# Tables on GpSimd, a second bank for the last unit, band copies on two queues, and a new order of ramp and drain

## The chip, the cores and the metric

The kernel runs on the eight NeuronCores of one Trainium2 chip. Each core takes two of the sixteen sequences and works alone; no data passes between cores. The time is the device time in microseconds of one execution, that of the slowest core. Each core has TensorE (PE), VectorE (DVE), ScalarE (ACT), GpSimd (POOL) and SyncE (SP), each with its own instruction stream, and semaphores between them. TensorE's clock has two levels here, 1.2 and 2.4 GHz; the granted clock of a stretch is given as a share of the higher.

## What is computed

Per sequence of 256 tokens and 128 features: layer norm, an attention with 16 heads of 8 features, layer norm, residual; then layer norm and six layers of windowed attention and feed-forward, layer norm, residual.

```python
def attn_layer(x, Wqkv, qs, ksc, Wo):
    q, k, v = (sh(q), sh(k), sh(v))          # 16 heads of 64
    q = l2norm(q) * qs
    k = l2norm(k) * ksc
    q = q * cos * scale + rotate_half(q) * sin * scale
    k = k * cos * inv + rotate_half(k) * sin * inv
    out = local_attention(q, k, v)           # windows of 32, each sees itself and the one before
    return out @ Wo
def ffn_layer(x, g, bln, W1, b1, W2, b2):
    xn = (x - mu) / jnp.sqrt(var + 1e-05) * g + bln
    a, gate = jnp.split(xn @ W1 + b1, 2, -1)
    return a * jax.nn.gelu(gate, approximate=False) @ W2 + b2
for i in range(DEPTH):
    x = attn_layer(shift_tokens(x), ...) + x
    x = ffn_layer(shift_tokens(x), ...) + x
```

## The kernel before

The first attention runs over eight items (two sequences by four groups of four heads): projection, scores, row maxima on DVE, which are turned and subtracted, scores again by keys, exponentials on ACT, and the mix with the values. Its functions begin with `a_`; `a_lower` subtracts the turned maxima. The layer norm behind it is done by `centre_seq`, `variance_seq`, `add_normed_seq` (the update of the residual, L1591) and `scale_seq` on DVE and by `seq_power` on POOL.

The six layers run over 24 units (layer, sequence, half of the tokens; unit u is of layer u // 4, and odd units are the second halves). A unit passes through four steps. `project` and `project_v` make queries (side 0), keys (side 1) and values on PE into the four banks `quad`; ACT squares them (`square`), DVE multiplies them with the tables (`cosines`, L1697, and `sines`, L1716), POOL adds the two (`rotate`, L1342), finds the inverse norms (`bound_squares`, `newton`) and scales (`scale_unit`, L1350). `turn_unit` turns them on PE into the turn bank (`turn_ps`), ACT and DVE take them, `scores` writes `wide_ps`, DVE lowers, ACT exponentiates, DVE sums (`row_sums`), POOL normalises (L1356), and DVE turns the probabilities in blocks (`turn_probs`, L1769). SP then copies them into a band (`spread_band`, seven or eight DMAs; L344 to L349), and `mix` multiplies band and values (L714). `unify`, `ff_turn`, `ff_turn_back`, `ff_up` (L780), `ff_down_of` and `turn_output` follow, and all of them but `ff_up` write one bank, `out_ps`.

A table is the rotary table times the scales of the layer, two products of 128x256 per layer (`make_table`, L1674), made on DVE in the first step of a layer.

The order of each engine is written out by hand: `unit_step(step)` in steps 4 to 22 works on units step, step - 1, step - 2 and step - 3 at once; `first_steps` is the ramp before it and `last_steps` the drain behind it. Every engine runs its list in order. `keep_busy(bank, times)` (L383) puts passes over zeros, 128x256 in bfloat16, into PE's list.

## Time and profile before

| | |
|---|---|
| median of 3 runs | 559.4 us (558.94 to 561.57) |
| profiled execution | 562.1 us |
| its spans, core 0 to 7 | 560.3, 555.5, 555.8, 553.5, 560.0, 557.9, 557.2, 557.8 us |
| busy on core 0 | PE 478.8 (85%), DVE 440.3 (79%), ACT 334.2 (60%), POOL 334.6 (60%) us |
| band copies | 180 DMAs on SP's queue, 2.0 us from issue to landing (median) |

The page is of core 0, the slowest. A row of a timeline gives the start, the time, the engine, the line of the kernel, the operation, what it writes and reads, how many instructions are merged in it, and in brackets the engine's idle time ahead of it with the one that ended it. A busy PE may be one at the lower clock; the granted clock is in the rows by stretch.

### The profile page before, as it was taken

Reading aid. Unit: us, or ns where it says so; the run is one execution under the profiler, and the core shown is the slowest. Engines: PE = TensorE matmul, PEld = TensorE weight load, DVE = VectorE, ACT = ScalarE, POOL = GpSimd, SP = SyncE. Lnnn points to the kernel's source line nnn. Section 1 sums busy time; section 2 is a strip of 40 time slices with the busy share of each in tenths; the row PEclk is TensorE's granted clock in tenths of the full one; section 3 lists DMA queues with packets and bytes.
Section 4 is the critical chain, followed back from the end, with each engine's and each line's share of the span. In section 5 each row is a group of like instructions: output and inputs, shape, how many; then the busy total and the mean of one; then the engine's idle time right before and its main releaser. Section 6 shows DMA issues by size and latency. Waiting matters only on the chain. (4 is left out here: it accounts for less than half of the span.)

```text
span 560.3 us, 12825 instructions; the slowest of 8 cores (553.5 to 560.3 us)
## 1 busy us (share of the span) xinstructions
PE 478.8 (85%) x4686; PEld 332.5 (59%) x4686; DVE 440.3 (79%) x690; ACT 334.2 (60%) x574; POOL 334.6 (60%) x396
## 2 busy tenths in 40 slices
PE   4699876868999999899998999989999899986764
PEld 2455432446766667676675676666767577665563
DVE  3657859986888988898889888898889888987612
ACT  2335541625677666766776667756786477664442
POOL 7200226794776776876776677767687577766201
PEclk9859986988999999999999999999999999999985
DMA  6700030011105113051121330311304100110210
GB/s 147 237 2 1 2 122 0 2 34 39 34 6 157 34 44 93 15 157 37 31 87 35 94 102 11 106 34 44 132 20 117 35 20 20 34 39 5 49 34 5
DMA packets 24861, 31.07 MB, mean 55 GB/s; under 512 B 4704, under 2 KB 15712, under 8 KB 24800
## 3 DMA queue, kind: packets, MB, share of 16 engines
q1 hardware_dynamic: 24512, 30.19, 20.0%
q8 instruction: 38, 0.62, 0.5%
q14 instruction: 23, 0.19, 0.1%
q10 hardware_dynamic: 288, 0.07, 0.1%
HBM read 18.18 MB, written 0.26 MB: 33 GB/s over the span
## 5 line engine op out<-in xcount | busy, mean ns | idle before, releaser
L1342 POOL TENSOR_TENSOR area<-area 128x1024 f32<-128x1024 f32 x48 | 113.5, 2365 | 58.5 <-DVE area L1716 44.0
L612 PE MATMUL quad<-w_qkv_sb,shifted 128*128 128x512 f32 x192 | 93.1, 610 | 2.1 <-ACT v_sb L1090 2.1
L1350 POOL TENSOR_TENSOR area<-area,rnorm 128x1024 f32<-128x1024 f32 x48 | 91.3, 1903 | 3.5
L655 PEld LDWEIGHTS rest<-ident_f,area 128*128 128x128 f32 x384 | 44.4, 143 | 43.3 <-issue 29.4
L655 PE MATMUL rest<-ident_f,area 128*128 128x128 f32 x384 | 60.8, 282 | 10.8 <-DVE k_bd L1730 4.5
L714 PE MATMUL rest<-band,v_sb 128*64 128x128 f32 x768 | 59.0, 289 | 5.2 <-DMA band<-probs_t 5.2
L1356 POOL TENSOR_TENSOR area<-area,row_inv 128x1024 f32<-128x1024 f32 x24 | 45.6, 1901 | 28.7 <-DVE row_inv L1761 28.7
L1046 ACT ACTIVATE area<-quad 128x1024 f32<-128x1024 f32 x48 | 49.1, 1023 | 21.5 <-PE quad L612 21.1
L1682 DVE TENSOR_REDUCE sumsq<-area 128x16 f32<-128x1024 f32 x48 | 58.1, 1215 | 3.4 <-ACT area L1046 0.6
L1697 DVE TENSOR_TENSOR area<-quad,table 128x1024 f32<-128x1024 f32 x48 | 58.5, 1218 | 1.5 <-issue 0.4
L1716 DVE TENSOR_TENSOR area<-quad,table 128x1024 f32<-128x1024 f32 x48 | 58.3, 1215 | 0.3 <-ACT area L1046 0.2
L739 PEld LDWEIGHTS rest<-att_t,w_o_sb 128*128 128x128 f32 x384 | 47.7, 197 | 13.4 <-issue 12.1
L1730 DVE COPY k_bd<-rest 64x512 f32<-64x512 f32 x48 | 33.3, 694 | 25.3 <-PE rest L655 25.0
L627 PE MATMUL quad<-w_qkv_sb,shifted 128*128 128x512 f32 x96 | 47.2, 615 | 6.3 <-DVE area L1716 4.8
L686 PE MATMUL rest<-k_bd,area 128*32 128x128 f32 x1536 | 51.9, 276 | 0.0
L739 PE MATMUL rest<-att_t,w_o_sb 128*128 128x128 f32 x384 | 48.7, 282 | 3.4 <-DVE y_xc L1826 2.1
L612 PEld LDWEIGHTS quad<-w_qkv_sb,shifted 128*128 128x128 f32 x192 | 33.8, 196 | 28.6 <-issue 27.6
L780 PE MATMUL quad<-ff_xn,w_sb 128*128 128x128 f32 (+1 forms) x288 | 39.5, 289 | 13.1 <-ACT ff_xn L1124 13.0
L714 PEld LDWEIGHTS rest<-band,v_sb 128*64 128x64 f32 x768 | 43.5, 140 | 9.2 <-DMA band<-probs_t 6.1
L1076 ACT ACTIVATE area<-rest 128x512 f32<-128x512 f32 x48 | 28.6, 595 | 29.7 <-PE rest L655 29.7
L686 PEld LDWEIGHTS rest<-k_bd,area 128*32 128x32 f32 x1536 | 39.0, 110 | 10.9 <-issue 10.9
L780 PEld LDWEIGHTS quad<-ff_xn,w_sb 128*128 128x128 f32 (+1 forms) x288 | 34.1, 184 | 17.7 <-ACT ff_xn L1124 13.3
(141 smaller groups left out, 873.7 us busy)
## 6 DMA issues: line engine op xcount, KB each, us to landing
band<-probs_t SPq DMA_DIRECT2D x180, 64.0 KB, 2.0
w_qkv_sb<-in_w_qkv SPq DMA_DIRECT2D x18, 512.0 KB, 6.7
w_o_sb<-in_w_o SPq DMA_DIRECT2D x6, 512.0 KB, 4.8
w_sb<-in_w SPq DMA_DIRECT2D x6, 341.0 KB, 4.8
w_sb<-in_w SPq DMA_DIRECT2D x6, 192.0 KB, 4.7
scales_sb<-in_scales SPq DMA_DIRECT2D x6, 128.0 KB, 4.7
area<-in_qk_pad SPq DMA_DIRECT2D x1, 512.0 KB, 5.5
resid<-in_x SPq DMA_DIRECT2D x2, 128.0 KB, 4.0
```

The source lines that it names most:

```text
L612: last = mm(unit_ps[side][:, i * CHUNK:(i + 1) * CHUNK], shifted[:, seq, tile * P:(tile + 1) * P], w_qkv_sb[:, layer % 2, at:at + CHUNK], ...
L655: last = mm(turn_ps[:, i * P:(i + 1) * P], rotated[:, u % 2, side, at:at + P], ident_f[:, :], start=True, stop=True, is_transpose=True)
L686: last = mm(wide_ps[w * WINDOW:(w + 1) * WINDOW, pair * P:(pair + 1) * P], q_t[:, u % 2, pair, w * WINDOW:(w + 1) * WINDOW], k_bd[:, seq, ...
L714: last = mm(wide_ps[rows, pair * P:(pair + 1) * P], v_sb[:, SEQS - 1 - seq, tile, feats], band[:, u % 2, 0:TILE_WINDOWS, probs_of], start= ...
L739: last = mm(out_ps[:, :], w_o_sb[:, layer % 2, pair, :], att_t[:, pair, :], start=pair == 0, stop=pair == PAIRS - 1)
L780: last = mm(to[0:rows, k, :], w1_sb[:, layer % 2, first + k * P:first + k * P + rows], ff_xn[:, :], start=True, stop=True)
L1046: av(squares[:, side, :], unit_ps[side], ACT.Square).then_inc(squared[side], 1)
L1342: tt(rotated[:, u % 2, side, :], rotated[:, u % 2, side, :], by_sin[:, side, :], ALU.add)\
L1350: tt(unit, unit, rnorm[:, side, :].unsqueeze(2).broadcast_to([P, HEADS, HEAD_DIM]), ALU.mult)\
L1682: red(sumsq[:, side, :], by_head(squares[:, side, :]), X, ALU.add).then_inc(summed[side], 1)
L1697: tt(by_head(rotated[:, u % 2, side, :]), by_head(unit_ps[side]), table[:, layer % 2, tile, 2 * side, :].unsqueeze(1).broadcast_to([P, HEA ...
L1716: tt(dst, src[:, :, ::-1, :], tab.unsqueeze(1).broadcast_to([P, HEADS, 2, HEAD_DIM // 2]), ALU.mult)\
```

## The change

Eight edits. (1) `make_table` moves from DVE to POOL: layers 0 and 1 in the ramp, each later layer in the last step of the layer before it, ahead of the first rotation. (2) All of unit 23's outputs go to the first 128 columns of the turn bank (`out_of`), and its `unify` no longer waits for unit 22. (3) For units 0, 22 and 23 the half of the band copies that fetches the window before is issued by ACT (`spread_band_before`) and not by SP. (4) PE gets more passes over zeros, each group ahead of a wait, in the first attention, ahead of the first units and in the drain. (5) to (8) The lists `first_steps`, `last_steps` and `a_last_items` of PE, ACT, POOL and DVE get another order.

```diff
+        last_out_ps = turn_ps[:, 0:P]
+        SPLIT_BANDS = (0, UNITS - 2, UNITS - 1)
+        def out_of(unit):
+            return last_out_ps if unit == UNITS - 1 else out_ps
...
             def spread_band(u):
...
+                    if u in SPLIT_BANDS:
+                        continue
...
             def a_project(i):
...
                 if i == 1:
+                    keep_busy(a_keyed_at, 9)
                     pe.wait_ge(a_qk_sb, 1)
...
                 elif i == 2:
+                    keep_busy(a_keyed_at, 8)
                     pe.wait_ge(a_qk_sb, 2)
...
             def a_scores(i):
...
+                    if i == 1 and pair > 0:
+                        keep_busy(a_keyed_at, 4)
...
             def a_turn_max(i):
...
-                keep_busy(a_max_at, 3)
+                keep_busy(a_max_at, 8 if i == 0 else 3)
...
             def a_mix(i, free):
...
+                if i >= A_ITEMS - 2:
+                    pe.wait_ge(a_maxed, 2 * A_ITEMS)
+                    keep_busy(quad, 7 if i == A_ITEMS - 2 else 4)
...
             def project(u, side):
...
+                    if u == 1:
+                        pe.wait_ge(a_exped, 2 * A_ITEMS)
+                        keep_busy(wide_ps, 13)
...
             def project_v(u):
...
+                if u < 2:
+                    pe.wait_ge(a_exped, 2 * A_ITEMS)
+                    keep_busy(wide_ps, 9 + 18 * u)
...
             def mix(u):
...
+                if u == 0:
+                    pe.wait_ge(stream_ready, SEQS)
+                    keep_busy(a_mix_at, 10)
                 pe.wait_ge(band_ready[u % 2], bands_ready(u))
...
             def unify(u):
...
-                if u >= 1:
+                if 1 <= u < UNITS - 1:
                     pe.wait_ge(ff_added, u)
-                if u - 1 >= LAST_UNITS[0]:
-
-                    pe.wait_ge(y_scaled, u - LAST_UNITS[0])
+                    if u - 1 >= LAST_UNITS[0]:
+
+                        pe.wait_ge(y_scaled, u - LAST_UNITS[0])
...
             def ff_turn(u):
...
+                if u >= UNITS - 2:
+                    keep_busy(wide_ps, 7)
...
             def ff_turn_back(u):
...
+                if u >= UNITS - 2:
+                    keep_busy(wide_ps, 12 if u == UNITS - 1 else 2)
...
             def ff_up(u):
...
+                if u == UNITS - 1:
+                    keep_busy(wide_ps, 3)
...
             def ff_down_of(u):
...
+                if u == UNITS - 1:
+                    keep_busy(wide_ps, 7)
...
         def _(pe):
...
             def last_steps():
...
-                unify(20)
                 project(23, 1)
-                ff_turn(20)
                 project(23, 0)
                 turn_unit(22, 0, 0)
+                unify(20)
...
+                turn_unit(23, 0, 1)
                 scores(23, 0)
                 ff_turn_back(21)
-                turn_unit(23, 0, 1)
+                scores(23, 1)
                 ff_up(21)
-                scores(23, 1)
                 ff_down_of(21)
...
                 unify(22)
                 ff_turn(22)
-                project_v(23)
                 ff_turn_back(22)
...
         def _(act):
...
             def a_last_items():
...
                 a_exponentials(7, 0)
-                a_take_out(6)
                 a_exponentials(7, 1)
                 take_normed_seq(0)
+                a_take_out(6)
...
+            def spread_band_before(u):
+                layer, tile, seq = place_of(u)
+                at = u % 2
+                act.wait_ge(probs_turned, u + 1)
...
+                for w in range(TILE_WINDOWS):
+                    src = slice(w * WINDOW, (w + 1) * WINDOW)
+                    if w > 0:
+                        act.dma_start(band[(w - 1) * WINDOW:w * WINDOW, at, w, :], probs_t[src, 0, :])\
+                           .then_inc(band_ready[at], 16)
...
             def first_steps():
...
                 square(3, 1)
-                take_unit(1, 0, 1)
+                spread_band_before(0)
+                exponentials(1)
                 take_unit(2, 1, 1)
-                exponentials(1)
                 take_out(0)
...
             def last_steps():
...
+                spread_band_before(22)
                 ff_affine(21)
...
                 ff_shift(22)
+                spread_band_before(23)
                 ff_affine(22)
-                take_v(23)
                 ff_gelu_of(22)
...
         def _(pool):
...
+            def make_table(layer):
...
+                pool.wait_ge(in_scales[layer % 2], loaded(layer))
...
+                for tile in range(TILES):
+                    tt(table[:, layer % 2, tile, :, :], rope_sb[:, tile, :, :], scales_sb[:, layer % 2, :, :], ALU.mult)\
+                        .then_inc(table_ready, 1)
+            def make_next_table(step):
+                if (step + 1) % LAYER_UNITS == 0 and step + 1 < UNITS:
+                    make_table((step + 1) // LAYER_UNITS)
...
             def unit_step(step):
...
                 scale_unit(step - 1, 0)
+                make_next_table(step)
                 rotate(step, 1)
...
             def first_steps():
...
+                make_table(0)
                 rotate(0, 0)
+                make_table(1)
                 bound_squares(0)
                 add_logarithms(0)
+                seq_power(1, 0)
                 newton(0)
-                seq_power(1, 0)
...
             def last_steps():
...
+                bound_squares(23)
                 ff_deviation(20)
-                rotate(23, 1)
-                bound_squares(23)
                 add_logarithms(23)
                 newton(23)
+                rotate(23, 1)
...
         def _(dve):
...
             def unit_step(step):
...
                 turn_probs(step - 2)
-                make_table(step)
                 cosines(step, 1)
...
             def last_steps():
...
                 row_maxima(23, 0)
-                lower(23, 0)
-                ff_gate(21)
                 row_maxima(23, 1)
                 lower(23, 1)
+                ff_gate(21)
+                lower(23, 0)
...
                 ff_add(22)
-                y_moments(22)
-                add_to_residual(22)
                 add_output(23)
                 ff_moments(23)
+                y_moments(22)
                 ff_scale(23)
+                add_to_residual(22)
```

## Rows read from the trace of the kernel before

**Rows 1.** Cores: span from first to last instruction, mean granted TensorE clock.
```profile
core 0: 560.3 us, clock 0.950
...
core 3: 553.5 us, clock 0.962
```

**Rows 2.** Stretches of core 0: length, busy us (instructions) per engine, granted clock, DMA.
```profile
core 0: us, PE busy (x) PEld busy (x) DVE busy (x) ACT busy (x) POOL busy (x), PEclk, DMA share, GB/s
23.00:40.00 17.00, 16.16 (x92) 9.30 (x90) 9.83 (x20) 5.85 (x7) 0.00 (x0) 0.50 0.14 43
...
67.00:74.00 7.00, 6.50 (x40) 2.75 (x41) 1.90 (x6) 3.46 (x9) 0.40 (x1) 0.53 0.00 1
...
98.00:122.00 24.00, 17.82 (x184) 9.98 (x182) 22.43 (x26) 13.07 (x26) 20.31 (x24) 1.00 0.06 15
...
122.00:129.00 7.00, 5.03 (x38) 4.33 (x39) 2.66 (x5) 1.59 (x3) 6.32 (x4) 0.51 0.08 20
...
163.00:490.00 327.00, 303.59 (x3205) 217.99 (x3203) 283.96 (x422) 226.74 (x395) 233.99 (x270) 1.00 0.23 63
...
542.00:560.00 18.00, 8.94 (x36) 7.25 (x35) 3.58 (x12) 4.51 (x8) 1.56 (x4) 0.59 0.03 8
```

**Rows 3.** Timeline, POOL, steps 16 and 17: start, us, instruction, idle before it.
```profile
370.01 2.36 POOL L1342 TENSOR_TENSOR area<-area 128x1024 f32<-128x1024 f32 x1 [3.21 <-DVE area L1716]
...
387.51 2.37 POOL L1342 TENSOR_TENSOR area<-area 128x1024 f32<-128x1024 f32 x1 [1.95 <-DVE area L1716]
```

**Rows 4.** Timeline, DVE, step 16: the table.
```profile
366.14 1.27 DVE L1674 TENSOR_TENSOR table<-rope_sb,scales_sb 128x256 f32<-128x256 f32 x2
```

**Rows 5.** Timeline, POOL, first layer norm of a sequence.
```profile
60.81 0.61 POOL L1301 TENSOR_TENSOR seq_sq<-area 128x256 f32<-128x256 f32 x1 [43.15 <-DVE area L1575]
```

**Rows 6.** Timeline, PE, first attention and the wait ahead of project_v(1).
```profile
15.39 1.10 PE L422 MATMUL rest<-area 128*128 128x256 f32 x4 [1.48 <-DVE a_qk L1501]
...
31.04 1.04 PE L383 MATMUL rest<-idle_b 128*128 128x256 bf16 x4
...
40.29 0.61 PE L383 MATMUL rest<-idle_b 128*128 128x256 bf16 x4
...
45.74 0.61 PE L383 MATMUL rest<-idle_b 128*128 128x256 bf16 x4
...
93.72 3.75 PE L627 MATMUL quad<-w_qkv_sb,shifted 128*128 128x512 f32 x4 [4.78 <-DVE area L1716]
```

**Rows 7.** Timeline, DVE, ramp.
```profile
63.62 0.61 DVE L1591 SCALAR_TENSOR_TENSOR resid<-area,seq_rstd,resid 128x128 f32<-128x128 f32 x2 [0.72 <-POOL seq_rstd L1262]
...
85.93 4.41 DVE L1591 SCALAR_TENSOR_TENSOR resid<-area,seq_rstd,resid 128x128 f32<-128x128 f32 x2 [0.41 <-POOL seq_rstd L1262]
...
128.62 0.69 DVE L1730 COPY k_bd<-rest 64x512 f32<-64x512 f32 x1 [4.25 <-PE rest L655]
```

**Rows 8.** Timeline, SP's queue: first issue, and band copies of unit 0.
```profile
0.73 0.43 SPq L312 DMA_DIRECT2D resid<-in_x  x1
...
117.97 1.23 SPq L344 DMA_DIRECT2D band<-probs_t  x2
...
121.77 0.59 SPq L346 DMA_DIRECT2D band<-probs_t  x1
```

**Rows 9.** Timeline, ACT: its queue's first issue, and take_out(23).
```profile
0.72 0.44 ACTq L1013 DMA_DIRECT2D area<-in_w_down  x1
...
537.94 1.02 ACT L1105 ACTIVATE att_t<-rest 128x1024 f32<-128x1024 f32 x1 [0.24 <-PE rest L718]
```

**Rows 10.** Timeline, PE: mix(0), and the drain.
```profile
123.85 3.68 PE L714 MATMUL rest<-band,v_sb 128*64 128x128 f32 x32 [3.25 <-DMA band<-probs_t]
...
523.89 1.97 PE L714 MATMUL rest<-band,v_sb 128*64 128x128 f32 x32 [0.64 <-DMA band<-probs_t]
...
533.35 1.60 PE L780 MATMUL quad<-ff_xn,w_sb 128*128 128x128 f32 x12 [0.55 <-ACT ff_xn L1124]
...
541.64 3.53 PE L739 MATMUL rest<-att_t,w_o_sb 128*128 128x128 f32 x16 [2.10 <-DVE y_xc L1826]
...
549.57 2.93 PE L780 MATMUL quad<-ff_xn,w_sb 128*128 128x128 f32 x12 [0.55 <-ACT ff_xn L1124]
```

More of the change, by code:

```diff
@@ L732, in unify @@
                     pe.wait_ge(stream_ready, SEQS)
-                if u >= 1:
+                if 1 <= u < UNITS - 1:
                     pe.wait_ge(ff_added, u)
-                if u - 1 >= LAST_UNITS[0]:
-                    pe.wait_ge(y_scaled, u - LAST_UNITS[0])
+                    if u - 1 >= LAST_UNITS[0]:
+                        pe.wait_ge(y_scaled, u - LAST_UNITS[0])
                 for pair in range(PAIRS):
-                    last = mm(out_ps[:, :], w_o_sb[:, layer % 2, pair, :], att_t[:, pair, :], start=pair == 0,
+                    last = mm(out_of(u)[:, :], w_o_sb[:, layer % 2, pair, :], att_t[:, pair, :], start=pair == 0,
                               stop=pair == PAIRS - 1)
@@ L794, in ff_down_of @@
                     rows = P if k < FF_BLOCKS - 1 else FF_LAST
-                    last = mm(out_ps[:, :], w2_sb[0:rows, layer % 2, k, :], ff_hidden[0:rows, k, :], start=k == 0,
+                    last = mm(out_of(u)[:, :], w2_sb[0:rows, layer % 2, k, :], ff_hidden[0:rows, k, :], start=k == 0,
                               stop=k == FF_BLOCKS - 1)
@@ L803, in turn_output @@
                 pe.wait_ge(ff_added, u + 1)
-                mm(out_ps[:, :], stream[:, seq, tile * P:(tile + 1) * P], ident_f[:, :], start=True, stop=True,
+                mm(out_of(u)[:, :], stream[:, seq, tile * P:(tile + 1) * P], ident_f[:, :], start=True, stop=True,
                    is_transpose=True).then_inc(y_turned, 1)
@@ L1226, in last_steps @@
                 exponentials(22)
+                take_v(23)
                 take_unit(23, 1, 0)
@@ L1336, in newton @@
                 tt(rnorm[:, :, :], a, g, ALU.mult).then_inc(newton_step, 1)
+            def make_table(layer):
+                if layer == 0:
+                    pool.wait_ge(in_const, 16 * CONST_LOADS)
+                pool.wait_ge(in_scales[layer % 2], loaded(layer))
+                if layer >= 2:
+                    for side in range(SIDES):
+                        pool.wait_ge(cos_done[side], (layer - 1) * LAYER_UNITS)
+                        pool.wait_ge(sin_done[side], (layer - 1) * LAYER_UNITS)
+                for tile in range(TILES):
[4 more added lines that the diff above has]
+                    make_table((step + 1) // LAYER_UNITS)
             def rotate(u, side):
@@ L1660, in half_heads @@
                 return ap.rearrange("p (h d) -> p h d", h=CHUNK_HEADS)
-            def make_table(u):
-                layer, at = divmod(u, LAYER_UNITS)
-                if at > 0:
-                    return
-                dve.wait_ge(in_scales[layer % 2], loaded(layer))
-                if layer >= 2:
-                    for side in range(SIDES):
-                        dve.wait_ge(cos_done[side], (layer - 1) * LAYER_UNITS)
-                        dve.wait_ge(sin_done[side], (layer - 1) * LAYER_UNITS)
-                for tile in range(TILES):
-                    tt(table[:, layer % 2, tile, :, :], rope_sb[:, tile, :, :], scales_sb[:, layer % 2, :, :], ALU.mult)\
-                        .then_inc(table_ready, 1)
             def sum_squares(u, side):
@@ L1941, in last_steps @@
                 lower(22, 1)
+                cosines(23, 0)
                 sines(23, 0)
-                cosines(23, 0)
                 ff_gate(20)
```

143 lines of the change are left out of this document (76 added, 67 removed).

## Prediction, made before the changed kernel ran

> **What bounds the kernel now.** I read the cores first [rows 1], then the granted clock stretch by stretch [rows 2], then each stretch's waits on the timelines of the engines. The share of busy time over the whole span is of little use here, since the kernel has three parts with different limits, and the change touches all of them.
>
> The middle (about 163 to 490 us) runs at the full clock [rows 2]. Its steps are a loop through DVE and POOL: the turned probabilities, the two products with the table (cosines and sines), the rotation on POOL, Newton's steps, the scaling, the second rotation, the normalising, and back to DVE. What to see is POOL's wait for the sines: 1.95 us in an ordinary step, 3.21 us in step 16, the first of a layer [rows 3], in which DVE makes two table products of 1.27 us together [rows 4] ahead of the cosines. The difference, 1.26, is the table's own time: nothing covers it.
>
> The ramp (to 163 us) and the drain (from 490 us) are bound by latency, and much of both runs at the lower clock of 1.2 GHz: the rows from 23 to 40, 67 to 74 and 122 to 129 us show 0.50 to 0.53, the last 18 us 0.59 [rows 2]. The cores differ mainly in where these stretches lie: core 3 was 6.8 us shorter than core 0 [rows 1].
>
> **The base of the sum** is the profiled execution: 562.1 us, the slowest core's span of 560.3 and 1.8 around it. It stands 2.7 us above the median of the runs shown, 559.4.
>
> **Part 1, tables on GpSimd.** DVE loses ten products in the steps, and two in the ramp where it goes on to wait for PE. In steps 8, 12, 16 and 20 that is 1.27 us each, 5.1 us; in step 4, behind which another wait stood, 0.7 at most. POOL gains the same products one step earlier, between a scaling and the first rotation. Their price there: the nearest row, a product of 128x256 float32 on POOL, took 0.61 us [rows 5], so 1.22 for two; a quarter of a rotation of 2.36 [rows 3] gives the same. In the step ahead POOL waits 1.95 us for DVE at just that place, so the products are covered, with 0.7 to spare. Without that cover they cost 4 x 1.2 = 4.9 us and the part is worth 1. Sum **5.8** (0 to 6.4). The Trainium skill's page "GPSIMD Engine Reference" (Elementwise — side-by-side cycle accounting) has GpSimd at about half VectorE's speed on such products; by that rule two take 2.5 us, 0.6 more than the wait, and the part would be 3.4; the trace, 0.61 on POOL against 0.64 on DVE, does not agree.
>
> **Part 2, passes in the first attention.** PE gets 9 and 8 passes over zeros ahead of the second and third projection, then 4 and 5 more. Four such passes took 0.61 us at the full clock and 1.04 at the lower [rows 6], so one takes at most 0.15 or 0.26. Nine, 1.4 us, fit into the wait of 1.48 us that stands there now [rows 6]; the eight stand before a like wait; the last five push the first turned maximum by up to 0.75. In return, an item took 9.25 us at the lower clock (from the passes at 31.04 to those at 40.29) and 5.45 at the full one (40.29 to 45.74) [rows 6]. The 17 us at 0.50 hold 1.85 items, which at the full clock take 10.1 us, so 6.9 less. I take **6.0** (-4.0 to 6.9; the lower end is all 26 passes at 0.26, less the two covered waits, with nothing won).
>
> **Part 3, passes ahead of the first units.** 7 and 4 stand ahead of the last two mixes of that attention, 13 ahead of project(1, 0), 9 and 27 ahead of project_v(0) and project_v(1). From 67 to 74 us PE was busy for 6.50 us at 0.53 [rows 2]; at the full clock that work takes half, at most 3.25 us less, and as DVE waited for it I take **2.8** (0 to 3.25). The longest group, 27 passes or 4.1 us, fits into the wait of 4.78 us in front of project_v(1) [rows 6]. The new waits on a_exped and a_maxed hold back project_v and the mixes queued behind them on PE, but the last exponential and maximum lie before 71 us, ahead of the first projection; I cost them at nothing.
>
> **Part 4, the new order of the ramp.** From 98 to 122 us DVE is busy for 22.43 us of 24 [rows 2], so DVE's time is the ramp's. Two updates of the residual took 4.41 us there, and the same pair 0.61 us earlier on [rows 7]: 3.8 us in which DVE waited while POOL rotated and scaled. The new order brings seq_power(1, 0) ahead of Newton's steps, so that the update can start as the sines end, before POOL's rotation. Against that, a_take_out(6) now stands behind the copy of the stream, which holds the last mix up by under 1 us, and POOL's second table may wait for layer 1's scales. I take **3.0** (-2 to 3.8).
>
> **Part 5, band copies of units 0, 22 and 23 on two queues.** SP issues a band's seven or eight copies 0.63 us apart: the first of unit 0 at 117.97, the last at 121.77 [rows 8], and mix(0) started 2.08 us after that one, at 123.85 [rows 10]. With four copies on SP and three on ACT the last leaves three places, 1.9 us, sooner. ACT's three issues (1.9 us) lie in its wait for take_unit(2, 1, 1); if that cover is gone, exponentials(1) is as much later. Two queues at once did not slow each other where the trace shows it: at 0.7 us SP's issue took 0.43 [rows 8] and ACT's 0.44 [rows 9]. The ten passes ahead of mix(0) should keep the clock up: mix(0) took 3.68 us, its like at the full clock 1.97 [rows 10]. 1.9 and 1.7, with 0.2 for the turn behind, are **3.8**; DVE waited 4.25 us there [rows 7] (0 to 4.25).
>
> **Part 6, the drain.** unify(23) started at 541.64, after PE had stood for 2.10 us until y_xc of unit 22 gave its bank free [rows 10]; what it reads was ready at 538.96, where take_out(23) ends [rows 9]. In the turn bank it starts at about 539.6: 2.0 us (PE's queue is late next). At the full clock ff_up takes 1.60 us, at the lower 2.93 [rows 10], a ratio of 1.83. By it unify(23) takes 1.9 and not 3.53, 1.6 less; ff_up lets the gate start only 0.65 sooner, since the Gelu is late next; the rest of PE's 8.94 us at the end [rows 2], 2.5 us, takes 1.1 less, of which I take 0.75. So 3.0 for the clock. The passes there (7, 12, 3, 7) lie beside waits for DVE, POOL and ACT; where one group outlasts its wait it costs the rest, up to 1 us. Bands: mix(22) waited 0.64 us for its last copy [rows 10], then lower(23) is late, so 0.6; mix(23) stands behind ff_up(22), so nothing. Against these: three issues on ACT ahead of ff_affine(21), 0 to 1.9 us, mostly beside scores(23, 1); unify(20) behind two projections, and POOL's rotation after Newton's steps instead of in their waits, 0 to 2. I take -0.6 for both. **5.0** (0 to 7).
>
> **Sum.** 5.8 + 6.0 + 2.8 + 3.0 + 3.8 + 5.0 = 26.4, so 535.7. Core 3 has 6.8 less to win from the clock in parts 2 and 3 and so comes to the same. As the slowest of eight cores counts, and one short fall left on one core costs about 2.8, I add half of that, 1.3. Forecast **537.0**, 4% under the median.
>
> **Rivals.** (a) *The clock falls as before.* Then 6.0 and 2.8 are lost, 1.7 of part 5 and 3.0 of part 6, and the time is 550.5. For it: from 23 to 40 us PE was busy for 16.16 us of 17 and the clock stayed at 0.50 [rows 2], so work alone did not raise it; against it: the passes fill the waits that lie before each fall. Chance 0.17. (b) *The orders give nothing*, part 4 at its lower end: 542.0. For it: the 3.8 us rest on which engine starts first. Chance 0.08. (c) *The two queues take turns*, so four and three copies leave no sooner than seven: 1.9 and 0.6 are lost, 539.5. The rows at 0.7 us speak against it. Chance 0.07. The Trainium skill's page "Perfetto Trace Analysis" (DMA Instruction — HWDGE) says that a sequencer locks the descriptor generator for its own use; by that rule (c) would hold, and the trace does not agree. (d) *Slower:* the added passes stand on the path at the lower clock. There are 134; at 0.26 us they take up to 35 us, and on top of (a) the time is 585. It decides from 45 passes on the path, as (a) leaves 11.6 us to be used up. For it: PE's queue is in order and each group stands ahead of real work; against it: the groups fit the waits named. Chance 0.03.
>
> **How the numbers follow.** The forecast's own case has 0.65 and its own range is 530 to 544. The range 529 to 550 takes in (b), (c) and what lies on the way to (a). A measurement of this kernel can tell about 0.5%, 2.8 us, from no change. Faster 0.95, same 0.02, slower 0.03: only (d) and a mixture of every lower bound are not faster.
>
> **What would show it.** Table products of about 0.6 us on POOL and first steps of a layer as long as their like (part 1); a granted clock of 1.00 from 23 to 40 us and in the last 18 us (2, 3, 6); the pair of residual updates near 0.61 us (4); mix(0) about 4 us after its transpose, not 6 (5); unify(23) right behind the turn of unit 22 (6). The forecast is wrong if the slowest core keeps a stretch at 0.50, or if a wait for POOL's table or for ACT's issues stands in the loop or the drain.

## The result: 2.8% less time, and the profile after

The changed kernel took **545.17 us** in the median beside 560.49 of the kernel before in the same comparison, a ratio of **0.9724** (95% interval 0.969 to 0.976). That is 15.3 us less; the forecast had 537.0, so 8.2 us of the gain are missing. The profiled execution took 545.83 us. The medians here and below are over all executions, of which a few (here one of 576.8 us) ran with the cores of one die at a lower clock; the ratios leave those out.

In the view of the cores the slowest is now core 3, and the granted clock is nearer to 1 than in [rows 1], but not at 1:

```profile
core 0: 539.2 us, clock 0.990
...
core 3: 544.0 us, clock 0.978
```

The stretches of core 0 that [rows 2] showed, after the change (busy us and instructions of each engine, then the granted clock, DMA's share and GB/s):

```profile
core 0: us, PE busy (x) PEld busy (x) DVE busy (x) ACT busy (x) POOL busy (x), PEclk, DMA share, GB/s
23.00:40.00 17.00, 15.72 (x151) 9.71 (x148) 13.13 (x29) 8.64 (x11) 0.00 (x0) 1.00 0.23 66
...
122.00:129.00 7.00, 6.04 (x115) 5.57 (x115) 5.96 (x10) 5.50 (x11) 3.77 (x9) 1.00 0.14 31
```

The first attention and the stretch of 122 to 129 us are at the full clock, where [rows 2] had 0.50 and 0.51. The same view of core 3, the slowest:

```profile
core 3: us, PE busy (x) PEld busy (x) DVE busy (x) ACT busy (x) POOL busy (x), PEclk, DMA share, GB/s
23.00:40.00 17.00, 15.70 (x149) 9.54 (x148) 13.34 (x29) 9.03 (x12) 0.00 (x0) 1.00 0.07 22
...
86.00:93.00 7.00, 6.12 (x16) 3.29 (x15) 3.99 (x5) 2.98 (x6) 4.34 (x5) 0.51 0.00 1
...
499.00:506.00 7.00, 7.00 (x77) 4.94 (x76) 3.17 (x5) 2.45 (x4) 0.56 (x1) 0.51 0.26 66
...
519.00:526.00 7.00, 6.01 (x48) 5.56 (x50) 1.16 (x4) 3.90 (x6) 0.00 (x0) 0.55 0.07 18
526.00:543.00 17.00, 11.24 (x105) 9.25 (x102) 5.00 (x17) 5.54 (x9) 2.33 (x6) 0.99 0.02 6
```

What to see: the very end (526 to 543) is at 0.99, as the change meant, but the clock is at about half in the middle of the drain and at 86 to 93 us. Core 0 of the kernel before had no low clock between 129 and 541 us. What a fall costs is on core 3's timeline of TensorE (start, us, instruction, idle before it):

```profile
496.88 0.63 PE L677 MATMUL rest<-ident_f,area 128*128 128x128 f32 x4 [1.69 <-DVE k_bd L1793]
...
499.53 1.94 PE L708 MATMUL rest<-k_bd,area 128*32 128x128 f32 x32
...
504.20 2.43 PE L811 MATMUL quad<-ff_xn,w_sb 128*128 128x128 f32 x12
...
509.23 3.57 PE L739 MATMUL rest<-band,v_sb 128*64 128x128 f32 x32
...
513.92 2.05 PE L764 MATMUL rest<-att_t,w_o_sb 128*128 128x128 f32 x16 [1.12 <-ACT att_t L1157]
...
519.44 0.30 PE L787 MATMUL rest<-ident_f,ff_xs 128*128 128x128 f32 x1 [1.88 <-DVE ff_xs L1859]
520.29 2.93 PE L811 MATMUL quad<-ff_xn,w_sb 128*128 128x128 f32 x12 [0.55 <-ACT ff_xn L1176]
```

mix(22) (L739) takes 3.57 and ff_up(22) (L811) 2.93 us; at the full clock the same work took 1.97 and 1.60 [rows 10]. Ahead of these stand waits of 1.1 to 1.9 us in which the change put no passes, or only two.

To see by stage where time went, I take four marks in every trace: the starts of the reciprocals of the row sums of units 0, 3 and 22 (VectorE's row_inv), and the end. The ranges are over the eight cores, in us. "More passes" names the experiment kernels below.

| kernel | median us | ratio to before | unit 0 at | 0 to 3 | 3 to 22 | 22 to end |
|---|---|---|---|---|---|---|
| before | 560.49 | 1 | 107.5–114.4 | 47.9–48.8 | 349.8–349.9 | 47.3–48.0 |
| after | 545.17 | 0.9724 | 103.7–106.2 | 45.1–45.6 | 344.9–345.3 | 44.1–48.3 |
| after, again | 544.23 | 0.9677 | 103.9–107.1 | 45.1–45.4 | 344.9–345.3 | 41.2–44.8 |
| + drain passes | 540.68 | 0.9590 | 102.3–107.1 | 45.2–45.6 | 345.0–345.3 | 41.2–41.3 |
| + ramp passes | 542.70 | 0.9627 | 102.2–106.4 | 45.1–45.5 | 345.0–346.6 | 41.1–46.5 |
| + both | 538.09 | 0.9568 | 102.4–104.3 | 45.1–45.5 | 344.9–345.3 | 41.2–42.3 |

On core 0 the stretch up to unit 3 became 13.9 us shorter (forecast 16.3: parts 2 to 5 and 0.7 of part 1), the loop 4.6 (forecast 5.1) and the drain 2.6 (forecast 5.0). The drain of the slowest cores (48.2 and 48.3 us) gained nothing.

### The profile page after: what moved, and what is told of

The parts are those of the page before. It is cut to its first block, busy times and chain, and to the rows that moved or that the text cites. A ratio compares the mean times of both kernels' runs of the same rounds, so it can differ in the third digit from the quotient of the medians.

```text
span 544.0 us, 13095 instructions; the slowest of 8 cores (539.1 to 544.0 us)
## 1 busy us (share of the span) xinstructions
PE 483.2 (89%) x4820; PEld 340.4 (63%) x4820; DVE 431.2 (79%) x678; ACT 334.3 (61%) x574; POOL 343.1 (63%) x408
## 4 chain that ended last, share of the span: by engine, by line
POOL 32%; issue 29%; DVE 12%; PE 6%; ACT 4%; POOLq 0%; SPq 0%; DVEq 0%; DMA 0%; ACTq 0%
POOL area L1417 15%; POOL area L1431 7%; DVE area L1779 5%; DVE area L1760 3%; POOL area L1425 2%; PE quad L631 2%; POOL ff_rstd L1318 2%; ACT ff_xn L1176 1%; PE rest L677 1%; POOL newton_b L1388 1%; POOL newton_a L1386 1%; POOL rnorm L1392 1%; POOL ff_var L1439 1%; ACT guess L1095 1%; DVE row_sum L1819 1%
## 5 line engine op out<-in xcount | busy, mean ns | idle before, releaser
L1417 POOL TENSOR_TENSOR area<-area 128x1024 f32<-128x1024 f32 x48 | 113.6, 2366 | 42.3 <-DVE area L1779 40.6
L631 PE MATMUL quad<-w_qkv_sb,shifted 128*128 128x512 f32 x192 | 91.6, 601 | 0.5 <-DVE area L1779 0.5
L1431 POOL TENSOR_TENSOR area<-area,row_inv 128x1024 f32<-128x1024 f32 x24 | 45.6, 1901 | 30.3 <-DVE row_inv L1824 30.3
L739 PE MATMUL rest<-band,v_sb 128*64 128x128 f32 x768 | 60.4, 292 | 2.6 <-DMA band<-probs_t 2.6
L764 PEld LDWEIGHTS rest<-att_t,w_o_sb 128*128 128x128 f32 x384 | 46.3, 192 | 11.9 <-issue 10.4
L708 PE MATMUL rest<-k_bd,area 128*32 128x128 f32 x1536 | 53.6, 282 | 0.0
L811 PE MATMUL quad<-ff_xn,w_sb 128*128 128x128 f32 (+1 forms) x288 | 40.3, 292 | 12.3 <-ACT ff_xn L1176 12.3
L649 PE MATMUL quad<-w_qkv_sb,shifted 128*128 128x512 f32 x96 | 46.0, 602 | 3.7 <-DVE area L1779 3.7
L764 PE MATMUL rest<-att_t,w_o_sb 128*128 128x128 f32 x384 | 47.0, 276 | 2.0 <-ACT att_t L1157 1.1
L739 PEld LDWEIGHTS rest<-band,v_sb 128*64 128x64 f32 x768 | 44.1, 142 | 6.6 <-issue 3.4
L708 PEld LDWEIGHTS rest<-k_bd,area 128*32 128x32 f32 x1536 | 40.1, 112 | 11.4 <-issue 11.3
L811 PEld LDWEIGHTS quad<-ff_xn,w_sb 128*128 128x128 f32 (+1 forms) x288 | 34.9, 188 | 17.0 <-ACT ff_xn L1176 12.6
```

The lines of the kernel that those rows point to most:

```text
L631: last = mm(unit_ps[side][:, i * CHUNK:(i + 1) * CHUNK], shifted[:, seq, tile * P:(tile + 1) * P], w_qkv_sb[:, layer % 2, at:at + CHUNK], ...
L708: last = mm(wide_ps[w * WINDOW:(w + 1) * WINDOW, pair * P:(pair + 1) * P], q_t[:, u % 2, pair, w * WINDOW:(w + 1) * WINDOW], k_bd[:, seq, ...
L739: last = mm(wide_ps[rows, pair * P:(pair + 1) * P], v_sb[:, SEQS - 1 - seq, tile, feats], band[:, u % 2, 0:TILE_WINDOWS, probs_of], start= ...
L764: last = mm(out_of(u)[:, :], w_o_sb[:, layer % 2, pair, :], att_t[:, pair, :], start=pair == 0, stop=pair == PAIRS - 1)
L811: last = mm(to[0:rows, k, :], w1_sb[:, layer % 2, first + k * P:first + k * P + rows], ff_xn[:, :], start=True, stop=True)
L1417: tt(rotated[:, u % 2, side, :], rotated[:, u % 2, side, :], by_sin[:, side, :], ALU.add)\
```

## Experiments

The theory: the missing time is the clock, which now falls in the middle of the drain, where the prediction saw none, and at 83 to 93 us. The rivals: the drain's new order, ScalarE's DMA issues or the bank bring less than reckoned; or VectorE paces these stretches and the clock lies beside its work. The runs were made in three groups and a single one, on four chips, whose kernel before took 562.3 to 564.1 us; so kernels of different groups are compared by their ratios.

**The kernel after, again.** No edit.

> The changed kernel as it stands, beside the kernels of this group on their chip. All theories: 0.9724 of the kernel before within the interval of the first measurement (0.969 to 0.976), 544 to 549 us. By the theory that the granted clock falls in the middle of the drain at places that differ from core to core, the stretch from the reciprocals of unit 22 to the end is 44 to 48.5 us, not the same on all cores, and the times scatter by about 2 us more than those of a kernel without such falls.

0.9677 (0.965 to 0.971), 544.23 us: just below the ratios that were expected. The drain was 41.2 to 44.8 us: not the same on all cores, though shorter than in the first profile and than expected. Core 7 alone had no low clock between 93 and 535 us, and its drain is the one of 41.2 us, with no pass added (columns as above):

```profile
495.00:535.00 40.00, 28.02 (x313) 22.51 (x311) 19.91 (x46) 17.85 (x29) 8.77 (x15) 1.00 0.12 30
```

The five times of this kernel spread over 3.1 us, those of the kernel with both additions over 1.3. Two measurements of one kernel thus differ by 0.5%, 2.6 us, and so much of the 8.2 can be the measurement.

**More passes in the drain.**

```diff
                 unify(21)
+                keep_busy(wide_ps, 14)
                 turn_unit(23, 0, 0)
+                keep_busy(wide_ps, 2)
                 ff_turn(21)
+                keep_busy(wide_ps, 3)
                 turn_unit(23, 0, 1)
...
+                keep_busy(turn_ps, 8)
                 ff_down_of(21)
+                keep_busy(turn_ps, 3)
                 turn_output(21)
                 mix(22)
+                keep_busy(turn_ps, 9)
                 unify(22)
                 ff_turn(22)
+                keep_busy(turn_ps, 14)
                 ff_turn_back(22)
+                keep_busy(turn_ps, 4)
                 ff_up(22)
                 mix(23)
                 ff_down_of(22)
+                keep_busy(turn_ps, 3)
                 turn_output(22)
```

> The changed kernel with 60 more passes over zeros in the middle of the drain, each ahead of a wait of TensorE that the trace of the changed kernel shows: 14, 2 and 3 after unify(21), 8 and 3 around ff_down_of(21), 9 ahead of unify(22), 14 and 4 ahead of the transposes back and ff_up of unit 22, 3 ahead of turn_output(22). Theory A (the 8 us that the forecast had too many were lost to the clock, which is 0.50 in parts of 497 to 526 us on every core of the changed kernel): the granted clock stays near 1.00 there, the stretch from the reciprocals of unit 22 to the end falls on cores 2 and 3 from 48.2 us to the 44 us of core 4, and the time from 545.2 to 540 to 542 us (ratio to the kernel before 0.965 to 0.968). Theory B (the drain's order, its moved DMA issues or the bank cost what is missing, and the clock lies beside waits): the clock rises but the time stays within 1.5 us of 545.2. Theory C (the passes come late and lie on the path): 546 to 549 us.

540.68 us, 0.9590 (0.956 to 0.962), 0.9% less than the kernel after in its second measurement. The drain is 41.2 or 41.3 us on every core, where it was 44.1 to 48.3 in the first profile of the kernel after and 41.2 to 44.8 in the second. The windows of core 3, first of this kernel, then of the kernel after:

```profile
core 3: us, PE busy (x) PEld busy (x) DVE busy (x) ACT busy (x) POOL busy (x), PEclk, DMA share, GB/s
495.00:505.00 10.00, 9.34 (x117) 7.20 (x118) 7.44 (x12) 3.93 (x8) 4.01 (x4) 1.00 0.19 49
505.00:515.00 10.00, 9.40 (x92) 7.71 (x91) 7.47 (x14) 5.36 (x9) 2.69 (x3) 1.00 0.01 2
515.00:525.00 10.00, 9.42 (x118) 8.20 (x116) 2.11 (x7) 4.92 (x7) 0.78 (x2) 1.00 0.28 67
```

```profile
495.00:505.00 10.00, 7.66 (x81) 4.92 (x81) 5.24 (x10) 3.56 (x6) 2.68 (x3) 0.71 0.18 46
505.00:515.00 10.00, 7.48 (x58) 6.54 (x58) 7.61 (x14) 4.24 (x6) 2.68 (x3) 0.78 0.01 2
515.00:525.00 10.00, 7.29 (x55) 6.20 (x54) 2.04 (x7) 4.51 (x8) 0.78 (x2) 0.73 0.25 66
```

TensorE is busy 9.3 to 9.4 of 10 us instead of 7.3 to 7.7, and the clock is 1.00 throughout. Theory A holds, and the clock cost more than it reckoned (it had the drain at 44 us and the ratio at 0.965 or more); passes on the path (C) would have lengthened the drain. The order, the bank and the issues are the same in both kernels, so they are not what was missing; and since core 7 above had the same 41.2 us without these passes, the full clock alone is enough for it, however it comes about.

**More passes in the ramp.**

```diff
-                    keep_busy(wide_ps, 9 + 18 * u)
+                    keep_busy(wide_ps, 9 + 46 * u)
```

> The changed kernel with 28 more passes ahead of project_v(1), where TensorE idles 3.7 us on core 3 (81.3 to 84.9 us) behind the 27 that are there, and where the clock is 0.50 to 0.64 from about 85 to 93 us on seven of eight cores (core 0 has no such stretch). Theory A (that stretch costs time): transposes and projections between 85 and 93 us run at full clock (project_v 1.9 instead of 2.6 to 3.8 us, project(2,1) 1.9 instead of 3.1), and the slowest core gains 1.5 to 3 us: 542 to 544 us. Theory B (VectorE sets the pace there, with 4.0 busy of 4.0 us from 82 to 86): the clock rises and the time stays within 0.8 us of 545.2. Theory C (passes on the path): 546 to 548 us.

542.70 us, 0.9627 (0.960 to 0.966). The windows of core 6, after and in this kernel:

```profile
84.00:91.00 7.00, 4.74 (x10) 2.49 (x10) 4.71 (x5) 0.38 (x1) 4.89 (x3) 0.53 0.00 1
```

```profile
84.00:91.00 7.00, 5.50 (x26) 3.03 (x24) 6.00 (x7) 3.16 (x7) 4.76 (x6) 1.00 0.00 1
```

The fall is gone on all cores but core 5 (core 3 has one at 99 to 102 us instead). Unit 0's reciprocals start at 103.7 us in the mean of the cores, instead of 104.7 and 105.2 in the two profiles of the kernel after: 1.0 to 1.6 us, at the lower end of theory A's 1.5 to 3. The rest of the ratio's gain over the first measurement may lie in a drain that happened to fall less (41.1 to 46.5 us); this is not shown.

**Both.**

> The changed kernel with both additions: 60 passes in the middle of the drain and 28 more ahead of project_v(1). Theory A (the falls of the clock are what the forecast missed; with the 60 passes alone the drain was 41.2 us on every core, with the 28 alone the fall at 83 to 93 us was gone on seven of eight cores): no low clock but in the last 5 us, the first reciprocals at 102 to 105 us on every core, the drain 41.2 us, spans of 534 to 537 us, ratio 0.952 to 0.958. Theory B (what the ramp gains is waited off before the layers start): as with the 60 alone, 0.959, 540.7 us.

**538.09 us, 0.9568 (0.954 to 0.959)**: 1.1% less than the changed kernel beside it. Unit 0's reciprocals start at 102.4 to 104.3, the drain is 41.2 to 42.3 us. The low clock is gone but for the last 3 us and one fall on core 2, at 99 to 103 us. The drain of 42.3 us (core 6) loses its 1.0 us ahead of unit 23, at the full clock, so not every such difference is the clock's. By its ratio it would be at 536.3 us beside a kernel before of 560.49. It is the base of the next six runs, since there the clock blurs less what a part is worth.

**Tables back on VectorE** (from both): the two products return to VectorE's step, ahead of the cosines.

```diff
                 turn_probs(step - 2)
+                make_table(step)
                 cosines(step, 1)
```

> The kernel with both additions of passes, with the tables of a layer back on VectorE at the places that they had in the kernel before, so that the part is measured with the clock held. Theory A, the prediction's own sum: four steps of 18.8 instead of 17.5 us (4 x 1.27 = 5.1) and 0.7 us in the ramp, 5.8 us slower than with both additions (bounds 0 to 6.4), the first step of each layer 1.3 us longer than its like. Theory B (the products on GpSimd delay its rotations, so part of the gain was given back): 3 to 4 us slower.

545.34 us, 0.9690 (0.966 to 0.972): 0.0122, or 6.8 us of 560.5. From unit 3 to unit 22 it takes 350.2 to 350.6 us, 5.3 more, and from 0 to 3 1.0 more, and unit 0 comes 0.6 sooner: 5.6 by the marks. Theory A.

**Unit 23 in the bank of all units** (from both):

```diff
-        last_out_ps = turn_ps[:, 0:P]
+        last_out_ps = out_ps
...
-                if 1 <= u < UNITS - 1:
+                if u >= 1:
```

with add_output(23) and ff_moments(23) behind unit 22's residual update again, and GpSimd's deviations in that order.

> The kernel with both additions of passes, with unit 23's outputs back in the bank of all units: unify(23) waits for the scaling of unit 22's outputs again, and VectorE and GpSimd finish unit 22 before they begin on 23, as before. Theory A, the prediction's own term: unify(23) starts 2.0 to 2.6 us later behind the transpose of unit 22 (before: 2.10 us of waiting for y_xc ahead of a product of 3.53), and the time is 2.0 us longer than with both additions. Theory B (mix(23) comes last anyway): within 0.7 us. Theory C (the extra wait also lets the clock fall at the end): 3 to 5 us longer.

542.39 us, 0.9638 (0.960 to 0.967): 3.9 us. TensorE's timeline, core 0:

```profile
521.49 0.33 PE L837 MATMUL rest<-ident_f,stream 128*128 128x128 f32 x1
523.93 3.65 PE L764 MATMUL rest<-att_t,w_o_sb 128*128 128x128 f32 x16 [2.10 <-DVE y_xc L1898]
```

With both additions unify(23) starts 0.16 us after that transpose and takes 1.95. Here it starts 2.44 after it, so 2.28 later, and takes 1.70 longer: A and C together. On seven of eight cores the clock falls behind this one wait; core 7, where it doesn't, has a drain of 43.6, 2.4 more than with both additions, which is the wait without the clock.

**Bands on one queue** (from both): SPLIT_BANDS empty, spread_band_before not called.

> The kernel with both additions of passes, with the band copies of units 0, 22 and 23 all on SyncE's queue, as before (ScalarE issues none). Theory A, the prediction's own terms: the last copy of unit 0's band starts 1.9 us later and so does mix(0), and unit 22's costs 0.6 us ahead of mix(22): together 2.5 us slower than with both additions, less what the three issues cost ScalarE. Theory B (the two queues take turns for the descriptors, the rival c of the prediction): the copies land as early from one queue as from two, and the time is the same within 0.6 us. Theory C (ScalarE's issues ahead of ff_affine(21) and ff_affine(22) cost more than the split brings): faster by 0.5 to 1.5 us.

542.18 us, 0.9657 (0.961 to 0.970): 5.0 us by ratio, 2.9 by the mean span of the cores in the two profiles (537.9 and 535.0). The band copies of unit 0 and mix(0) with both additions on core 0, then on one queue:

```profile
108.25 2.49 SPq L351 DMA_DIRECT2D band<-probs_t  x4
...
108.25 2.14 ACTq L1155 DMA_DIRECT2D band<-probs_t  x3
...
112.25 1.97 PE L739 MATMUL rest<-band,v_sb 128*64 128x128 f32 x32 [1.35 <-DMA band<-probs_t]
```

```profile
108.17 1.38 SPq L351 DMA_DIRECT2D band<-probs_t  x2
...
112.13 0.59 SPq L355 DMA_DIRECT2D band<-probs_t  x1
...
114.21 1.97 PE L739 MATMUL rest<-band,v_sb 128*64 128x128 f32 x32 [1.82 <-DMA band<-probs_t]
```

From the first issue to mix(0) it is 4.00 us with two queues and 6.04 with one: 2.04 us. B falls: four issues took 2.49 us (0.62 each) beside three of 0.71, so that all seven were out after 2.5 us, and on one queue after 4.55 (108.17 to 112.72). On core 3 the longer wait (3.12 us) brought the clock down, and mix(0) took 3.68 us; five cores had such a fall at 112 to 119 us. In the drain C shows as well, but less: from unit 22's reciprocals to 23's the one queue is 0.5 to 0.6 us shorter (12.2 instead of 12.7 or 12.8), since ScalarE has no issues ahead of ff_affine(21); behind them it takes 29.2 to 30.1 instead of 28.5 to 29.0.

**Old order of the ramp** (from both): first_steps and the end of the first attention of all four engines as before.

> The kernel with both additions of passes, with the order of the ramp as before on TensorE, ScalarE, GpSimd and VectorE (the tables still on GpSimd, first in its queue; the split bands and all passes kept). Theory A, the prediction's part 4: 3.0 us slower than with both additions (bounds -2 to 3.8), and VectorE's pair of residual updates of sequence 1 takes some 4.4 us again instead of 0.6. Theory B (with the clock held and the tables off VectorE the order gives nothing, the rival b): within 1 us. Theory C (order and tables work together, so that GpSimd's tables stand ahead of what the old order needs): 4 to 7 us slower.

544.32 us, 0.9688 (0.965 to 0.973): 6.7 us. Unit 0's reciprocals start 4.6 us later in the mean (107.9 and 103.3). The row of the pair of updates on core 0 (VectorE), here and in the kernel after with the centring behind it:

```profile
77.69 4.41 DVE L1678 SCALAR_TENSOR_TENSOR resid<-area,seq_rstd,resid 128x128 f32<-128x128 f32 x2 [0.51 <-POOL seq_rstd L1327]
```

```profile
78.19 0.66 DVE L1669 SCALAR_TENSOR_TENSOR resid<-area,seq_rstd,resid 128x128 f32<-128x128 f32 x2 [0.54 <-POOL seq_rstd L1318]
...
79.39 2.54 DVE L1653 SCALAR_TENSOR_TENSOR area<-seq_sum,resid 128x256 f32<-128x256 f32 x1
```

The pair is short again with the new order, but the centring, 0.42 us in the old order, takes 2.54: pair and centring together went from 4.83 to 3.20, 1.6 us. Each of the two long times lies beside GpSimd: in the old order it rotates and scales from 77.6 to 82.0 us, in the new one it rotates from 79.3 to 81.7. The other 3 us lie in the other moves and in a fall of the clock that seven cores have at 76 to 81 or 91 to 97 us. Core 5, the one without such a fall, starts unit 0 at 106.3 us, 3.1 after the mean with both additions; by this one core some 3 of the 4.6 us are the order's and the rest the clock's.

**Old order of the drain** (from both).

> The kernel with both additions of passes (but for 3 ahead of a transpose that the old order moves), with the order of the drain as before on all four engines; the bank of its own for unit 23, the split bands and the order behind unify(23) that the bank needs are kept. Theory A, the prediction's term: the new order itself costs 0 to 2 us for unify(20) and the rotation behind Newton's steps, against nothing gained, so the old order is 0 to 1 us faster. Theory B (the new order is what makes the drain 41.2 us on every core, as project_v(23) and scores(23, 1) come earlier): the old order is 2 to 5 us slower, the drain 43 to 46 us.

541.37 us, 0.9624 (0.958 to 0.967): 3.1 us, the drain 43.3 to 44.9. This is only in part the order. From the passes behind unify(21) to the start of unify(22) it is 15.84 us on core 0 instead of 14.86, and this is the order's 1.0 us. Later project_v(23) stands in the wait ahead of the transpose back, and my passes behind it:

```profile
513.36 1.89 PE L649 MATMUL quad<-w_qkv_sb,shifted 128*128 128x512 f32 x4
515.09 1.91 PE L392 MATMUL rest<-idle_b 128*128 128x256 bf16 x16
516.84 0.27 PE L787 MATMUL rest<-ident_f,ff_xs 128*128 128x128 f32 x1
```

The two fill 3.48 us (513.36 to 516.84), where with both additions 2.26 lie between the same transposes (512.14 to 514.40), so 1.2 us are the passes'. By the marks the drain of core 0, where no fall stands in either, is 2.1 us longer than with both additions (43.4 and 41.3), and these two account for it.

**No passes ahead of the first units** (from both): those at the last two mixes of the first attention, project(1, 0), project_v(0), project_v(1) and mix(0).

> The kernel with both additions of passes, without those ahead of the first units: 7 and 4 ahead of the last two mixes of the first attention, 13 ahead of project(1, 0), 9 and 55 ahead of project_v(0) and (1), 10 ahead of mix(0). The passes in the first attention and in the drain stay. Theory A, the prediction's terms: the clock falls to 0.50 between 60 and 100 us and at mix(0), as in the kernel before at 67 and 122 us; 2.8 us there and 1.7 at mix(0), 4.5 us slower than with both additions (542 to 543). Theory B (VectorE sets the pace of the ramp, so the clock there lies beside its work): within 1.5 us of 538. Theory C (a fall there lasts longer than the prediction reckoned, as at 83 to 93 us in the changed kernel): 6 us or more.

545.09 us, 0.9662 (0.962 to 0.971): 5.3 us, and 5.4 by the mean span of the cores, between A and C. The clock falls where it was expected, core 0:

```profile
63.00:70.00 7.00, 6.51 (x25) 3.11 (x26) 0.00 (x0) 2.04 (x6) 0.00 (x0) 0.52 0.00 0
83.00:97.00 14.00, 8.47 (x17) 4.40 (x18) 9.22 (x11) 4.31 (x8) 9.15 (x9) 0.51 0.01 2
117.00:121.00 4.00, 4.00 (x36) 3.48 (x36) 3.81 (x5) 0.79 (x1) 1.67 (x2) 0.57 0.00 0
```

**No passes in the first attention** (from the kernel after).

> The changed kernel without the passes that it puts into the first attention (9 and 8 ahead of a_project(1) and (2), 4 ahead of a pair of a_scores(1), and 3 instead of 8 ahead of the first transpose of maxima); those ahead of the units stay. The prediction gave these passes 6.0 us (bounds -4.0 to 6.9), and the last cut of the first attention is 5.6 us earlier on core 0 after than before. Theory A: the clock falls to 0.50 from about 23 to 40 us as in the kernel before, the rest of the time is as in the changed kernel, and the time is 550 to 552 us. Theory B (the stretch is bound by VectorE and ScalarE, and the new order of the ramp made the difference): within 1.5 us of 545.2. Theory C (the passes change where the clock falls later, so that the loss is larger): 553 us or more.

549.58 us, 0.9735 (0.970 to 0.977): 3.3 us by the ratio to the kernel after in its second measurement, but 0.6 by that to the first, within the intervals. The marks say more: unit 0's reciprocals start at 108.4 us in the mean of the cores, where the two profiles of the kernel after have 104.7 and 105.2, so 3.2 to 3.7 later. On core 0, its slowest, the old stretch is back, and unit 0's reciprocals start at 112.6 us:

```profile
23.00:40.00 17.00, 16.46 (x84) 9.95 (x84) 9.37 (x18) 5.85 (x7) 0.00 (x0) 0.50 0.27 77
```

On three cores the low stretch is only 3 to 4 us long here and unit 0 comes at 104.9 to 106.5, so the passes' worth differs from core to core, and the slowest one counts.

**No passes in the drain** (from the kernel after).

> The changed kernel without the passes that it puts into the drain (7 ahead of the transposes to tokens of units 22 and 23, 2 and 12 ahead of those back, 3 and 7 ahead of the feed-forward of 23). The prediction gave them 3.0 us (0 to 4.5, by the costs of matrix products at the end of the kernel before at 0.59 of full clock). Theory A: ff_up(23) and ff_down_of(23) at 0.50 as before (3.5 and about 1.9 instead of 1.6 and 0.94 us), unify(23) after a fall: 548 to 550 us. Theory B (these passes lie beside waits for VectorE and GpSimd and the clock at the end doesn't matter): within 1 us of 545.2.

548.93 us, 0.9712 (0.967 to 0.976): 2.0 us by the ratio to the second measurement of the kernel after, nothing by that to the first (0.9724). Core 6, the slowest, has from unit 23 on what the kernel before had:

```profile
537.31 2.93 PE L805 MATMUL quad<-ff_xn,w_sb 128*128 128x128 f32 x12 [0.55 <-ACT ff_xn L1168]
541.20 1.65 PE L820 MATMUL rest<-ff_hidden,w_sb 128*128 128x128 f32 x6 [0.96 <-DVE ff_hidden L1861]
```

The clock falls as A has it, but what that costs is not shown: the drain, 46.4 us in the mean of the cores, was 45.8 and 43.4 in the two profiles with the passes, and the ratio's interval takes in B.

## Why the prediction was right and where it failed

| part | forecast us | found us, by ratio unless said |
|---|---|---|
| 1 tables | 5.8 | 6.8 (5.6 by the marks) |
| 2 first attention | 6.0 | 0.6 or 3.3 (3.2 to 3.7 by the marks) |
| 3, and the clock of mix(0) in 5 | 2.8 + 1.7 | 5.3 |
| 4 order of the ramp | 3.0 | 6.7 (4.6 by the marks) |
| 5 and 6, bands on two queues | 1.9 + 0.6 | 5.0 (2.9 by the spans, 2.0 of it measured at mix(0)) |
| 6 bank of unit 23 | 2.0 | 3.9 (2.3, and 1.7 by the clock) |
| 6 order of the drain | -0.6 | 3.1 (2.1 by the marks on core 0: 1.0 the order, 1.2 passes in its way) |
| 6 passes in the drain | 3.0 | 0 or 2.0 |

A difference of two of these ratios is good to 2 to 3 us by their intervals. They add up to more than the whole of 24 us: where a part is taken out of a kernel that otherwise holds the clock, the wait that it leaves can bring the clock down too, as the runs show for the bank and the bands; the rest of the excess may be these errors.

**The sum nearly held, the term for what is left of the falls did not.** The measured 545.17 lies above the forecast case's own range (530 to 544) and inside the outer one (529 to 550), which was held open for what lies on the way to rival (a); that is what came. The forecast's sum was 535.7 ahead of the 1.3 us for the slowest of eight cores. The step that failed is this one: "one short fall left on one core costs about 2.8, I add half of that, 1.3." In the changed kernel two to four falls were left on each core: seven of eight had one at 83 to 93 us, and all had two or three between 497 and 526. On the slowest core the falls in the drain alone cost 7.0 us (48.2, and 41.2 without a fall). With passes at these two places the ratio is 0.9568, or 536.3 us of 560.49, a gain of 24.2 of the 26.4 us. That is another kernel, with 88 more passes, and that it comes so near the sum is in part luck: its core 0 gained 13.5 us up to unit 3 (16.3 forecast) and 4.5 in the loop (5.1), but 6.2 in the drain (5.0). Which term of the ramp is 2.8 us too large stays open. The prediction had named the sign: "wrong if the slowest core keeps a stretch at 0.50". Core 3 kept four ahead of the last 3 us.

**Why the falls were not foreseen.** Part 6 priced the clock from core 0's last 18 us alone and took the rest of the drain as running at the full clock, as on core 0. Another core of the kernel before showed otherwise, in a stretch that the prediction does not use (core 1):

```profile
core 1: us, PE busy (x) PEld busy (x) DVE busy (x) ACT busy (x) POOL busy (x), PEclk, DMA share, GB/s
510.00:516.00 6.00, 5.82 (x49) 4.80 (x50) 3.30 (x6) 2.61 (x5) 0.78 (x2) 0.50 0.25 59
```

Four of the eight cores (1, 2, 5 and 6) had it. Of the waits shown above, those of 1.69 us ahead of turn_unit(23, 0, 0) and of 1.12 ahead of unify(22) were there before the change too, and it puts no passes there. The one of 1.88 ahead of the transpose back of unit 22 is new: project_v(23) filled it before, the new order took it out, and two passes came in its place. The prediction had no term for that wait. In part 3, the 27 passes were held against a wait of 4.78 us [rows 6] at up to 0.15 us each, 4.1 us; they took 3.11 us, and 3.67 us of idle time came behind them on core 3, as the passes end sooner at the full clock and the wait had grown to 6.8.

**Part 1 held in size.** From unit 3 to 22 the kernel became 4.5 to 4.9 us shorter (4 x 1.27 = 5.1 forecast). The products on GpSimd, over all layers, core 3:

```profile
L1405 POOL TENSOR_TENSOR table<-rope_sb,scales_sb x12: 726/730/922, 60.8 to 406.2; 128x256 f32<-128x256 f32 x12
```

0.73 us, not 0.61; two take 1.46, still under the wait of 1.95 that covers them [rows 3]. The 0.64 us that the prediction set against it for VectorE is the mean of two unlike products (kernel before, core 0; shortest, median and longest in ns):

```profile
L1674 DVE TENSOR_TENSOR table<-rope_sb,scales_sb x12: 380/415/939, 68.6 to 439.8; 128x256 f32<-128x256 f32 x12
```

In step 16 the first of the pair starts at 366.14, while GpSimd's scaling runs (364.90 to 366.80), and takes 0.94 us; the second, with GpSimd idle, takes 0.41. So some 0.5 of the 1.27 us that the change took off VectorE were a wait for GpSimd. The Trainium skill's page "GPSIMD Engine Reference" (Elementwise — side-by-side cycle accounting) has GpSimd at about half VectorE's speed on such products. The prediction read the trace as against it, and that was wrong: 0.73 against 0.41 is a ratio of 1.8, close to the page's. By an estimate from the page's rule and the 0.41, two products take 1.6 us, which the wait covers too, so the rule would not have brought the part down to 3.4.

**Part 4** was right in sign and in the wait that it named, VectorE's beside GpSimd's rotation, but the wait moved to the centring: 1.6 of the 3.8 us came from it. About as much, by the one core without a fall, came from moves that the prediction had not priced.

**Part 5.** Two queues do work side by side: 2.04 us against 1.9. On core 3 of the profiled kernel mix(0) starts 4.70 us after the end of its transpose (113.64, and 107.70 + 1.24), with 5.90 before: 1.2 us. Its issues took 0.80 us each, which on four is 0.7 more than in the run above:

```profile
108.96 3.21 SPq L351 DMA_DIRECT2D band<-probs_t  x4
...
108.97 2.40 ACTq L1146 DMA_DIRECT2D band<-probs_t  x3
...
113.64 1.97 PE L739 MATMUL rest<-band,v_sb 128*64 128x128 f32 x32 [1.94 <-DMA band<-probs_t]
```

So rival (c) falls. The Trainium skill's page "Perfetto Trace Analysis" (DMA Instruction — HWDGE) has the descriptor generator locked for one sequencer's use. That seven issues on two queues were out after 2.5 or 3.2 us, and on one after 4.55, does not agree with their going strictly one by one.

**Part 6 at the very end** held: unify(23) stands right behind the transpose of unit 22's output, ff_up(23) takes 1.60 us instead of 2.93 [rows 10].

```profile
528.91 0.33 PE L837 MATMUL rest<-ident_f,stream 128*128 128x128 f32 x1 [0.45 <-DVE stream L1878]
...
529.08 1.95 PE L764 MATMUL rest<-att_t,w_o_sb 128*128 128x128 f32 x16
...
535.35 1.60 PE L811 MATMUL quad<-ff_xn,w_sb 128*128 128x128 f32 x12 [0.22 <-ACT ff_xn L1176]
```

Rival (a) came true in part, in the drain and at 83 to 93 us, and (b) fell. Of (d) little was seen: 60 and 28 passes more made the kernel faster, and only in the old order of the drain did passes stand in the way, for 1.2 us.

## What to carry to other kernels

Price a wait of TensorE not by its length alone, but by what runs behind it too: one wait of 2.1 us cost 2.3 us and then 1.7 by the clock. Read the granted clock on every core, not only on the slowest, since falls lie elsewhere on each; and after an edit that fills some waits, go through those that are left, in the order of TensorE's queue. Where the drain's last falls were gone, the cores agreed (41.2 or 41.3 us on all eight, with the 60 passes); where they differ by several us in one execution, look for falls first.

## What was not expected of the hardware

The clock can stay low while TensorE never stands: 7.00 of 7.00 us busy at 0.51 on core 3 from 499 to 506. And busy time is a poor guide to it: from 23 to 40 us core 0 is at 0.50 with 16.46 us busy of 17 (84 matmul instructions, without the passes) and at 1.00 with 15.72 (151, with them); in the drain core 7 of the second measurement is at 1.00 from 495 to 535 us with 28.02 us busy of 40. The same program had its falls at other places on each core, so that one stage took 44.1 us on one core and 48.3 on another in one execution.
